# Order of three pieces of work in a fused first layer: fine angles, a kernel's spectrum, and the feed-forward middle

**Trace summary.** One profiled execution on the slowest core, in us unless ns is written; L12 is line 12 of the kernel. 1 busy time (PEld: TensorE's weight loads), 2 busy tenths in 40 slices (PEclk: granted clock), 3 DMA queues, 4 the chain that ended last, 5 costly groups with the idle time before them and its releaser, 6 DMA issues. The chain is left out here.

```text
span 1816.7 us, 26376 instructions
## 1 busy us (share of the span) xinstructions
PE 1646.0 (91%) x8531; PEld 1232.6 (68%) x8531; DVE 1210.5 (67%) x3350; ACT 944.1 (52%) x2288; POOL 481.8 (27%) x457
## 2 busy tenths in 40 slices
PE   5288895899799998999989999998999999989998
PEld 3176663677566665899976666665798899856564
DVE  6978857668366635378757666666878877655553
ACT  4745653555444444465644334223677677655443
POOL 4577661210100000044442000000554555410000
PEclk9579997899999999999999999999999999999999
DMA  3000000000777892000238538470000000021111
GB/s 113 1 2 1 1 1 17 31 1 1 185 148 155 151 162 65 6 2 1 50 122 157 117 80 158 84 168 3 25 1 1 25 1 1 1 93 47 36 43 39
DMA packets 56036, 104.30 MB, mean 57 GB/s; under 512 B 7249, under 2 KB 11322, under 8 KB 55899
## 3 DMA queue, kind: packets, MB, share of 16 engines
q1 hardware_dynamic: 54794, 101.37, 25.4%
q10 hardware_dynamic: 1104, 1.24, 0.3%
HBM read 100.42 MB, written 2.16 MB: 56 GB/s over the span
## 5 line engine op out<-in xcount | busy, mean ns | idle before, releaser
L775 PE MATMUL L_ffn_ps_acc<-L_ffn_hidden,L_ffn_down 128*128 128x512 f32 x640 | 325.7, 593 | 1.4 <-DVE L_ffn_hidden L905 1.1
L1724 POOL TENSOR_TENSOR room<-room,L_xattn_share 128x616 f32<-128x616 f32 x128 | 155.3, 1214 | 135.3 <-DVE L_xattn_share L1665 133.8
L838 ACT ACTIVATE L_ffn_middle<-L_ffn_ps_h 128x512 f32<-128x512 f32 x132 | 77.8, 598 | 164.6 <-PE L_ffn_ps_h L267 159.4
L265 PE MATMUL L_ffn_ps_h<-L_ffn_x_high,L_ffn_up_high 128*128 128x512 f32 x224 | 152.7, 682 | 5.3 <-POOL L_ffn_up_low L703 5.3
L912 DVE TENSOR_TENSOR L_ffn_hidden<-L_ffn_middle,L_ffn_share 128x512 f32<-128x512 f32 x128 | 88.9, 709 | 97.6 <-ACT L_ffn_middle L845 78.5
L896 DVE TENSOR_TENSOR L_ffn_gated<-L_ffn_middle,L_ffn_ps_h 128x512 f32<-128x512 f32 x132 | 90.5, 686 | 93.0 <-ACT L_ffn_middle L838 47.4
L265 PE MATMUL L_ffn_ps_h<-L_ffn_x_high_odd,L_ffn_up_high 128*128 128x512 f32 x224 | 152.3, 680 | 0.0
L775 PEld LDWEIGHTS L_ffn_ps_acc<-L_ffn_hidden,L_ffn_down 128*128 128x128 f32 x640 | 118.2, 189 | 32.6 <-issue 5.9
L1657 DVE TENSOR_REDUCE L_xattn_less<-L_xattn_ps_s 128x1 f32<-128x616 f32 x128 | 102.2, 798 | 46.9 <-PE L_xattn_ps_s L267 46.5
L833 ACT ACTIVATE L_ffn_hidden<-L_ffn_middle 128x512 f32<-128x512 f32 x136 | 84.2, 629 | 94.2 <-PE L_ffn_ps_acc L775 49.5
L265 PE MATMUL L_xattn_ps_s<-L_xattn_keys_T_high,L_xattn_x_high 128*128 128x308 f32 x384 | 124.5, 324 | 6.3 <-DVE L_xattn_x_low L1651 2.6
(11 more groups left out here) (582 smaller groups left out, 4194.7 us busy)
## 6 DMA issues: line engine op xcount, KB each, us to landing
L_ffn_share<-L_ffn_shares SPq DMA_DIRECT2D x64, 512.0 KB, 11.6
L_ffn_share_rest<-L_ffn_shares SPq DMA_DIRECT2D x64, 512.0 KB, 15.9
L_ffn_share<-L_ffn_shares SPq DMA_DIRECT2D x32, 256.0 KB, 3.5
room<-L_ffn_ups SPq DMA_DIRECT2D x15, 512.0 KB, 6.3
L_ffn_down<-L_ffn_downs SPq DMA_DIRECT2D x6, 512.0 KB, 10.3
L_ffn_down<-L_ffn_downs SPq DMA_DIRECT2D x8, 256.0 KB, 6.4
l_cos<-dft_cos SPq DMA_DIRECT2D x1, 1024.0 KB, 5.4
l_sin<-dft_sin SPq DMA_DIRECT2D x1, 1024.0 KB, 7.7
```

The costliest lines, as they stand in the source:

```text
L265: pe.matmul(out, w_high, x_high, start=True, stop=False)
L775: pe.matmul(ps_acc[:], down(c), hidden[:, n % HIDDEN, :], start=(c == 0), stop=(c == N - 1 and kind != "gelu")).then_inc(hid_used, 1)
L1724: pool.tensor_tensor(scaled[:, n % 2, :], prob[:, n % 2, :], share[:, n % 4, :].to_broadcast([PART, UNIT]), ALU.mult).then_inc(scaled_read ...
```

**Old kernel.**

| what | value |
|---|---|
| median of 3 runs | 1817.25 us (1811.45 to 1821.81) |
| the profiled execution's own time | 1818.52 us |
| its span in the profile | 1816.7 us |
| mean granted TensorE clock, share of full speed | 0.954 |
| busy: PE / DVE / ACT / POOL | 91% / 67% / 52% / 27% of the span |
| first 306 us (setup and the first layer's attention): PE / DVE / ACT / POOL busy | 213.36 / 235.60 / 169.43 / 172.27 us |
| VectorE's idle time in 126 to 257 us, by what it waited for | total 8.0 us (GpSimd), k_side 6.9 us (ScalarE), turned y 4.7 us (TensorE), backward transform 3.0 us (TensorE) |

**Reference program.**

```python
# scores -> the 32 largest of 154 per head -> softmax -> values -> FiLM (scale, shift)
# S4D state-space mixing of u (length L = 512, as an FFT convolution):
dt = exp(log_dt); dtA = dt[:, None] * (A_re + 1j * A_im)
K  = 2.0 * einsum('dn,dnl->dl', dC, exp(dtA[:, :, None] * arange(L))).real
Kf = rfft(K, n=2 * L); xf = rfft(x, n=2 * L)
y  = irfft(xf * Kf.T)[:, :L] + x * D_skip
# then, on xt = x_text + modulated y
h  = layernorm(xt, g_ffn, b_ffn)
h  = gelu(h @ W1 + b1) @ W2 + b2          # 128 -> 512 -> 128
out = layernorm(xt + h, g_norm_out, b_norm_out)
```

**Change tried.** The fine angles are multiplied in steps 2 to 5, each piece later by two steps, and the first waits until VectorE has reduced the coarse angles. The first piece of spectrum is put into step 19, ahead of the forward transform there, and the others one step earlier each; the addition of the skip term that it needs goes ahead of the modulation of that tile. The feed-forward middle of a block has four slices, laid into the room of `angle`. With them, all four up-projections come ahead of the down-projections, and the four GELUs of a block stand in one step.

```diff
--- before.py
+++ after.py
@@ -2596,6 +2596,7 @@
         mag, cmag = angle, cang
         over = coarse[:].rearrange("p d c -> p (d c)").rearrange("p (k n) -> p k n", k=4)
         hidden_last = fine[:].rearrange("p d b -> p (d b)")[:, 0:4 * BLOCK].rearrange("p (k n) -> p k n", k=4)
+        hidden4 = angle[:].rearrange("p d b -> p (d b)")[:, 0:4 * BLOCK].rearrange("p (k n) -> p k n", k=4)
         znT_last = over[:, 2, :]
         ms, half_ms = cang[:, 0, 0:J], cang[:, 1, 0:J]
         bits, guess = two_n[:, 0:J], two_n[:, J:2 * J]
@@ -2774,7 +2775,7 @@
                     pe.wait_ge(hid_ready, n + 1)
                     if c == 0:
                         pe.wait_ge(scaled_done, b + 1)
-                    pe.matmul(ps[:, ACC, :], w2[:, c, :], hidden[:, n % 2, :], start=(c == 0), stop=(c == 3)).then_inc(a_ready, 1)
+                    pe.matmul(ps[:, ACC, :], w2[:, c, :], hidden4[:, c, :], start=(c == 0), stop=(c == 3)).then_inc(a_ready, 1)
 
                 def turn_y(b):
                     pe.wait_ge(y_kept, b + 1)
@@ -2848,6 +2849,8 @@
                             turn_prob(i - 2)
                     if r == 1 and 0 <= i - 2 < TILES:
                         film(i - 2)
+                    if g == 19:
+                        kernel_spectrum(0)
                     if r == 3 and 0 <= i - 2 < TILES:
                         forward(i - 2)
                     if 1 <= g <= 2:
@@ -2860,8 +2863,8 @@
                                       stop=True).then_inc(v_ready, 1)
                     if 13 <= g <= 16:
                         kernel_group(g - 13)
-                    if 20 <= g <= 23:
-                        kernel_spectrum(g - 20)
+                    if 20 <= g <= 22:
+                        kernel_spectrum(g - 19)
                     b = blocks_at(g, 29)
                     if b is not None:
                         turn_y(b)
@@ -2879,10 +2882,10 @@
                         up(4 * b + 1)
                     b = blocks_at(g, 26)
                     if b is not None:
+                        up(4 * b + 2)
+                        up(4 * b + 3)
                         down(4 * b)
-                        up(4 * b + 2)
                         down(4 * b + 1)
-                        up(4 * b + 3)
                     b = blocks_at(g, 27)
                     if b is not None:
                         down(4 * b + 2)
@@ -2902,10 +2905,10 @@
                 n = 4 * (LAST - 1)
                 up(n)
                 up(n + 1)
+                up(n + 2)
+                up(n + 3)
                 down(n)
-                up(n + 2)
                 down(n + 1)
-                up(n + 3)
                 down(n + 2)
                 down(n + 3)
                 turn_normed(LAST)
@@ -2994,10 +2997,10 @@
 
                 def gelu(n):
                     act.wait_ge(h_ready, n + 1)
-                    if n >= 2:
-                        act.wait_ge(a_ready, n - 1)
                     c = n % 4
-                    nc.scalar.activation(hidden[:, n % 2, :], ps[:, ODD if c % 2 else EVEN, :], ACT.Gelu,
+                    if n >= 4:
+                        act.wait_ge(a_ready, n - 3)
+                    nc.scalar.activation(hidden4[:, c, :], ps[:, ODD if c % 2 else EVEN, :], ACT.Gelu,
                                          bias=m.col("b1")[:, c:c + 1]).then_inc(hid_ready, 1)
 
                 def keep_normed(b):
@@ -3059,11 +3062,10 @@
                         keep_scores(i + 1)
                     if r == 2 and 0 <= i - 2 < TILES:
                         keep_film(i - 2)
-                    for offset in (26, 27):
-                        b = blocks_at(g, offset)
-                        if b is not None:
-                            gelu(4 * b + 2 * (offset - 26))
-                            gelu(4 * b + 2 * (offset - 26) + 1)
+                    b = blocks_at(g, 26)
+                    if b is not None:
+                        for c in range(4):
+                            gelu(4 * b + c)
                     if r == 3 and i < TILES:
                         weigh_all(i)
                     if 1 <= g <= 2:
@@ -3499,12 +3501,19 @@
                             pool.wait_ge(scaled_done, b + 1)
                             pool.tensor_tensor(z[:, b % 2], z[:, b % 2], scaled[:], ALU.add).then_inc(z_done, 1)
                         mask(i + 1)
+                        if g == 18:
+                            pool.wait_ge(kg_kept, 13)
+                            pool.wait_ge(skip_in, 16)
+                            pool.tensor_tensor(kernT[0:1, 0, :], kernT[0:1, 0, :], skip, ALU.add).then_inc(skip_added, 1)
                         if 0 <= i - 2 < TILES:
                             modulate(i - 2)
                     if r == 3 and 0 <= i - 1 < TILES:
                         average(i - 1)
-                    if g <= 3:
-                        pool.tensor_tensor(angle[:, chunk(g), :], across(turns[:, chunk(g)], FINE), along(fine_l, CHUNK),
+                    if 2 <= g <= 5:
+                        k = g - 2
+                        if k == 0:
+                            pool.wait_ge(state_dve, 3)
+                        pool.tensor_tensor(angle[:, chunk(k), :], across(turns[:, chunk(k)], FINE), along(fine_l, CHUNK),
                                            ALU.mult).then_inc(state_pool, 1)
                     if g == 5:
                         pool.wait_ge(den_inverted, 1)
@@ -3518,10 +3527,6 @@
                         pool.wait_ge(c2_ready, 1)
                         pool.wait_ge(state_act, 5)
                         pool.tensor_tensor(csin[:], csin[:], across(c2, COARSE), ALU.mult).then_inc(csin_scaled, 1)
-                    if g == 18:
-                        pool.wait_ge(kg_kept, 13)
-                        pool.wait_ge(skip_in, 16)
-                        pool.tensor_tensor(kernT[0:1, 0, :], kernT[0:1, 0, :], skip, ALU.add).then_inc(skip_added, 1)
                     if 12 <= g <= 15:
                         pool.wait_ge(state_act, 12)
                         k = g - 12
```

**Outcome.** Faster: a run takes 0.66% less time than it did.

The kernel with the change took 1804.74 us (median of 7 runs, 1800.68 to 1807.91), against 1817.25 us for the kernel before (median of 7 runs, 1811.45 to 1821.81): a ratio of 0.9934, 95% interval 0.992 to 0.9948, so 0.5 to 0.8% faster. 31 runs of the kernel before beside the first four experiments had a median of 1815.4 us, so the gain is 10.7 to 12.5 us.

The account below looks back on a forecast made before the run. VectorE was taken to bound the first layer where the change acts first, TensorE the later layers. Angles 4 us, spectrum 3.5 and slices 0 made 7.5 us off 1817.25, so 1809.5 us, range 1801 to 1816 us.

Parts of the forecast that it names:

- the likeliest case: Whole kernel: 7.5 us off 1817.25 us, so 1809.5 us.
- GpSimd holds VectorE's coarse pass out: First layer, coarse pass: 10.00 us falls to about 1.5 plus up to 1.4 for GpSimd's mask, freeing about 7.5 us.
- 3 to 4 us given back in step 5: Step 5: subtraction, fourth fine-angle piece and mask in one run beside VectorE's last two fine passes cost 3 to 4 us.
- The rest of the lead kept to the end: After step 5: the angles' net gain of about 4 us stays, and later layers, bound by TensorE, carry the shift.
- 3.5 of 5 us for the spectrum: First spectrum: 2 us of work fill TensorE's 1.90 us gap; of VectorE's 5.01 us wait, 3.5 us are won.
- the slow forward transform behind the gap: Spectrum stretch: TensorE idles 1.90 us ahead of a forward transform and then runs it slowly; no separate size given.
- Nothing for the four slices: Feed-forward middle: third up-projection needs the GELU TensorE already awaits 1.12 us; same work follows without a gap, worth 0.
- The sum: Whole kernel: 4 us from the angles plus 3.5 us from the spectrum, 7.5 us off 1817.25 us.
- The range: Whole kernel: 1801 to 1816 us, from no net gain by the angles to both gains in full.
- The strongest way to slower: Moved angle pieces hold VectorE out as long, also beside fine passes; TensorE's order returns the spectrum's gain; about 1820 us.

Follow-up runs that it names:

- the first four experiments: Each against the kernel before: fine angles alone 0.9974; their new places without the wait 1.0005; first spectrum piece moved alone 0.9977; four slices alone 0.9996.

**Why the prediction was right, and which of its steps were not.**

The measured time, 1804.74 us, lies in the forecast range of 1801 to 1816 us, on the fast side; the likeliest case, 1809.5 us, was 4.8 us too slow. The forecast had given 0.53 to a change of at most 0.5% and 0.42 to a gain above that; the gain, 0.5 to 0.8%, fell into the second. There are two causes of nearly one size. The main one is that VectorE's pass over the coarse angles no longer stands beside an unbroken run of GpSimd's: it takes 2.54 us in place of 10.00, and that part alone was worth 4.7 us of time. The other is the first piece of spectrum in TensorE's gap, worth 4.2 us alone. The intervals of the two overlap widely.

**GpSimd holds VectorE's coarse pass out: right.** The prediction had the pass at about 1.5 us plus up to 1.4 us for GpSimd's mask; it took 2.54 us, a gain of 7.46 us where 7.5 was said (its own terms give 7.1 to 8.5). With the fine angles at their new places but without the wait the pass took 8.15 us and the time stayed (1.0005). So it is the end of GpSimd's run that counts, and the later place alone brings nothing. The pass ended 1.08 us after GpSimd's last instruction behind six, 1.09 us behind five and 1.08 us behind two; a pass of half the size, 0.74 us when alone, ended 0.56 us after the one it had waited for. That fits a pass that does none of its work until the run has ended. The Trainium skill (SBUF — State Buffer, the section on two separate sides) calls the port pair that the two engines share an exclusive lock, which the loser waits for until the instruction ends. The trace agrees for the mask: the pass ended 1.08 us after it. In the long run it shows more than that: the pass did not get in at the end of any GpSimd instruction, but only at the end of the run. That the port is the cause is argued and not shown, as every run here changed only the order of the work.

**3 to 4 us given back in step 5, where the fourth angle piece meets VectorE's fine passes: too large.** VectorE's lead was 7.46 us after the pass and 5.6 us when its next picking began behind the fine passes (from the start of the coarse pass on, 23.76 us in place of 29.32), so 1.9 us were given back. The engines took turns there: VectorE's four passes took 1.82, 2.97, 0.94 and 1.36 us, together 7.09 in place of 5.20, where the prediction had one held through the subtraction, the angle piece and the mask in one. This is the step that failed most clearly.

**The rest of the lead kept to the end: not quite.** The prediction had no loss behind that point. With the angles alone 1.1 us more were lost there, at the scores of a later step and at the backward transform, so that 4.5 us of the lead arrived. The kernel with the pieces moved but without the wait lost the same 1.1 us; whether the moved pieces or the clock did it, no run here shows. The angles alone were worth 4.7 us of time (ratio 0.9974, 0.996 to 0.9988; 3.5 us by the medians) where 4 was said. That the net came so close is partly luck, as the two misses stand against each other.

**3.5 of 5 us for the spectrum: right within the noise, with the clock unpriced.** VectorE's wait for the first spectrum fell from 5.01 to 0.91 us. Its wait for the backward transform grew from 2.20 to about 3.7 us, which is less than it won at two later spectra, for which it no longer waited (1.94 us before). The spectrum alone was worth 4.2 us (ratio 0.9977, 0.9965 to 0.9988). In its one trace the part of the layer was only 2.7 us shorter. The prediction named the slow forward transform behind the gap but did not price it: the granted clock of that stretch went from 0.50 to 1.00. With the piece computed twice, so that only the gap was filled, the first spectrum came 2.6 us sooner after the start of the picking ahead of it, of 4.5 us with the piece moved. But two kernels that left the gap open and only moved the fine angles had 1.3 us of this as well, with a granted clock of 0.72 there. So the filled gap is worth 1.2 to 2.6 us in that stretch, and the work taken out of the later stretch 1.9 us. In time the twice-computed piece showed no gain (0.9998, 0.9985 to 1.0012), so that split rests on one trace a kernel.

**Nothing for the four slices: right.** Alone they gave 0.9996 (0.9985 to 1.0007), and the change without them 0.9936 (0.9915 to 0.9956), against 0.9934 with them. In the first block VectorE's wait for the total fell by 1.71 us and its wait for the turned y rose by 1.72 us, as TensorE had the same work behind the same GELU. In single traces the layer's part was 0.9 us shorter with the slices alone and 0.7 us longer with them in the full change.

**The sum.** Forecast were 7.5 us. The two parts apart measured 4.7 and 4.2 us, together 8.9 (7.5 by the medians); both in one kernel, 0.0064 of 1815.3 us, or 11.6 us (10.3 by the medians). Each single term thus agrees with its run within the noise, and the gain of the whole is larger than their sum by 2 to 3 us. The intervals of the ratios (some 4 to 7 us wide) leave open whether the two help each other or whether that is chance, and the cause of that part stays open. TensorE's clock, which differed between executions of one kernel, may be behind it; that was not tested.

**The range.** Its reasons do not reach its ends: no gain from the angles leaves 1813.75 us, and both gains in full, 7.5 and 5 us, give 1804.75 us. That the measured time equals the latter is a coincidence, since neither gain came in full in its own run.

**The strongest way to slower** was that the moved pieces would hold VectorE out as long as before. That is nearly what happened without the wait: 8.15 us for the coarse pass and 6.71 in place of 5.20 us for the fine ones. Even then the time only came back to that of before (1815.72 against 1815.4 us).

**What to carry to other kernels.**

Read a large element-wise pass on VectorE against what GpSimd does in the same microseconds: if it takes far longer than its like and ends just after GpSimd's last instruction (1.08 us for 128x2048 here, 0.56 us for 128x1024), it was waiting. Moving GpSimd's work two steps later brought nothing here as long as the run stayed unbroken; the same move with a wait in GpSimd's stream, so that its run ends, brought 4.7 us. Put GpSimd's long operations beside work of VectorE's that the trace shows to be insensitive (here MAX8 and MATCH_REPLACE8, 2.0 us a round in either case). A piece of TensorE work moved into a gap can be worth more than its own length, since what follows may run at the higher clock: here a piece of 2 us brought the next result 4.5 us nearer. Compare with more than one trace before crediting the clock, as it also came back sooner in kernels that left the gap. Where the wait that is shortened is followed by one that another chain sets, the second grows by what the first lost, as with the slices.

**What the runs showed of the hardware.**

The coarse pass on VectorE took 10.00 us across six GpSimd instructions that followed each other without a break (40.81 to 49.80 us), and 8.15 us across five; it never got in between them, and finished 1.08 and 1.09 us after the last. Behind the fine passes of step 5, in the same kernels, the engines took turns one instruction at a time (VectorE's passes of 1.82, 2.97, 0.94 and 1.36 us with GpSimd's instructions between them). What makes the difference, no run here shows.

GpSimd's instructions pay too when VectorE is first: an operation on 128x4 elements that mostly takes 0.2 us took 2.25 us behind a pass of 128x2048, in the kernel before and in the one with the change.

TensorE's clock differs between executions of one kernel. In the kernel with the spectrum computed twice, three of ten runs took 1818.3 to 1819.5 us at a mean granted clock of 0.952 to 0.953, and the other seven 1813.0 to 1815.7 us at 0.956 to 0.960. Behind a gap of 1.9 us ahead of the same forward transform, the 6 us that followed were granted 0.50 in the kernel before and 0.72 in the kernel with only the fine angles moved, where the transform took 1.73 us in place of 2.07.
